# LSTM sweeps: zero sweep moved into the computation of z, candidate gate's sum moved to ScalarE and GpSimd

**Profile.** How to read it: one execution, slowest core, us unless ns; L and a number is a source line. 1 busy time by engine, 2 the same in 40 slices (tenths; PEclk the granted TensorE clock), 3 DMA queues, 4 the chain that set the end, 5 groups by cost and what they waited for, 6 DMA issues and landing times.

```text
span 1060.6 us, 14915 instructions
## 1 busy us (share of the span) xinstructions
PE 950.7 (90%) x4981; PEld 553.4 (52%) x4981; DVE 622.6 (59%) x1094; ACT 444.2 (42%) x873; POOL 307.4 (29%) x478
## 2 busy tenths in 40 slices
PE   3799899999999999999945999999998889998774
PEld 1445344555444444444733566677775557765443
DVE  5967756300222332222338999943349997568997
ACT  7635342000320001222257666722236664347785
POOL 2422121000220000000036555522225554555552
PEclk9999999999999999999976999999999999999997
DMA  8000010000040000011153000000000000000003
GB/s 262 1 0 1 1 50 2 1 1 1 0 160 1 1 0 30 20 40 40 30 243 145 1 1 2 1 1 1 2 1 1 2 1 1 2 1 2 1 1 98
DMA packets 10709, 30.34 MB, mean 29 GB/s; under 512 B 916, under 2 KB 1104, under 8 KB 10385
## 3 DMA queue, kind: packets, MB, share of 16 engines
q1 hardware_dynamic: 10641, 29.43, 8.0%
HBM read 16.62 MB, written 12.80 MB: 28 GB/s over the span
## 4 chain that ended last, share of the span: by engine, by line
PE 66%; DVE 17%; ACT 7%; issue 4%; POOL 4%; DMA 0%; DVEq 0%; SPq 0%; POOLq 0%; ACTq 0%
PE ps L788 21%; PE ps L768 13%; DVE arena L1235 8%; PE ps L586 7%; PE ps L719 6%; PE ps L700 6%; DVE arena L1248 5%; PE ps L601 3%; PE ps L724 3%; PE ps L707 3%; PE ps L637 3%; ACT arena L968 3%; POOL arena L536 2%; POOL arena L553 2%; ACT arena L969 1%
## 5 line engine op out<-in xcount | busy, mean ns | idle before, releaser
L788 PE MATMUL ps<-arena 128*128 128x312 bf16 (+1 forms) x3072 | 431.1, 297 | 67.5 <-DVE arena L1235 39.0
L788 PEld LDWEIGHTS ps<-arena 128*128 128x128 bf16 x3072 | 290.0, 97 | 208.7 <-DVE arena L1235 74.6
L536 POOL TENSOR_TENSOR arena<-arena 128x313 f32<-128x313 f32 (+1 forms) x160 | 121.3, 758 | 488.8 <-ACT arena L969 488.8
L1235 DVE TENSOR_TENSOR arena<-arena,ps 128x1252 f32<-128x1252 f32 (+1 forms) x144 | 206.6, 1435 | 85.8 <-PE ps L788 85.7
L968 ACT ACTIVATE arena<-arena 128x939 f32<-128x939 f32 (+1 forms) x160 | 157.5, 984 | 191.8 <-DVE arena L1235 191.8
L1248 DVE TENSOR_TENSOR_SCAN arena<-arena 128x313 f32<-128x313 f32 (+1 forms) x160 | 159.2, 995 | 11.5 <-POOL arena L536 11.5
L768 PE MATMUL ps<-arena 128*128 128x512 f32 (+1 forms) x384 | 134.6, 512 | 0.0
L768 PEld LDWEIGHTS ps<-arena 128*128 128x128 f32 x384 | 72.3, 189 | 61.3 <-issue 61.1
L1088 DVE TENSOR_SCALAR arena<-arena 125x500 bf16<-125x500 int16 x208 | 71.7, 345 | 26.4 <-PE ps L637 23.8
L979 ACT ACTIVATE arena<-arena 128x313 f32<-128x313 f32 (+1 forms) x160 | 72.8, 455 | 19.2 <-DVE arena L1248 18.5
L586 PE MATMUL ps<-arena 128*125 128x512 f32 x160 | 72.8, 612 | 1.6 <-ACT arena L875 1.3
(11 more groups left out here) (154 smaller groups left out, 736.9 us busy)
## 6 DMA issues: line engine op xcount, KB each, us to landing
zx_kept<-arena SPq DMA_DIRECT2D x1, 10000.0 KB, 26.1
arena<-in_L_gnn_w SPq DMA_DIRECT2D x4, 1024.0 KB, 12.6
arena<-in_x SPq DMA_DIRECT2D x5, 448.0 KB
out<-arena SPq DMA_DIRECT2D x10, 224.0 KB
arena<-in_L_gnn_fc_w SPq DMA_DIRECT2D x1, 1024.0 KB, 11.4
arena<-in_L_ffn_W_f SPq DMA_DIRECT2D x1, 1024.0 KB, 5.5
arena<-in_L_ffn_W_i SPq DMA_DIRECT2D x1, 1024.0 KB, 8.9
arena<-in_L_ffn_W_o SPq DMA_DIRECT2D x1, 1024.0 KB, 10.8
```

The lines of the kernel that those rows point to most:

```text
L536: nc.gpsimd.tensor_tensor(g[:, 1, :], g[:, 1, :], g[:, 3, :], ALU.mult).then_inc(ig_ready, 1)
L788: mm = nc.tensor.matmul(ps[:, 4 * (n % 2) + q, 0:w], w_part[part][:, k, q, j * P:(j + 1) * P], oper[sw.source][:, k, a:a + w], start=(part ...
L1235: nc.vector.tensor_tensor(z if sw.keep else g, z, ps[:, half:half + 4, 0:w], ALU.add)\
```

**Timings so far.**

- median of 3 runs: 1063.3 us (1062.31 to 1063.73)
- profiled execution, its own time: 1062.3 us
- its span: 1060.6 us
- granted TensorE clock, mean: 0.975
- TensorE matmul busy: 950.7 us, 90%, 4981 instructions
- VectorE busy: 622.6 us, 59%
- ScalarE busy: 444.2 us, 42%
- GpSimd busy: 307.4 us, 29%
- chain that ended last: PE 66%, DVE 17%, ACT 7%, issue 4%, POOL 4%

**Task.**

```
x = x + gnn(layernorm(x))        # two graph layers over 20000 edges, N = 1250 rows, D = 512
x = x + lstm(layernorm(x))       # one sequence of N = 1250 steps

# lstm, step t, with [x_t, h_{t-1}] @ W + b for each gate
f, i, o = sigmoid(z_f), sigmoid(z_i), sigmoid(z_o)
c_tilde = tanh(z_c)
c_t = f * c_{t-1} + i * c_tilde
h_t = o * tanh(c_t)
```

**Change tried.** The products of z are ordered by chunk of features instead of by column block, and the units of sweep 0 stand between them: each of ScalarE, VectorE and GpSimd works on a unit as soon as its part of z is out. Sweep 0 has gate and cell buffers of its own, which lie where the residual x is; x is therefore stored to DRAM ahead of it and loaded back after it. The weights of z are loaded in four parts, one for each chunk, and the pieces of the recurrent weights pass through two slots instead of three.

In plain sweeps VectorE adds z to three gates. ScalarE copies the candidate gate's sum of unit n+1 from PSUM to SBUF, between the sigmoid and the tanh of unit n, and GpSimd adds z to it in SBUF, after the two multiplications that it had.

```diff
@@ -166,17 +168,22 @@
...
-        gates_at = SPLIT_AT + 3 * OPN
-        cells_at = gates_at + LIVE * 4 * WIN
+        FIRST_LIVE = 3
+        oper_at = SPLIT_AT + LIVE * WIN
+        gates_at = oper_at + 3 * OPN
         BASE_AT = W_AT + HALF - K * N
-        assert cells_at + LIVE * WIN <= BASE_AT
-        oper = [region(SPLIT_AT + n * OPN, OPN).bitcast(BF16).rearrange("p (k n) -> p k n", k=K) for n in range(3)]
+        assert gates_at + LIVE * 4 * WIN <= BASE_AT and FIRST_LIVE * 5 * WIN <= T * D
+        assert oper_at + (K - 1) * (N + 2) // 2 <= WX_AT + K * D + D
+        oper = [region(oper_at + n * OPN, OPN).bitcast(BF16).rearrange("p (k n) -> p k n", k=K) for n in range(3)]
...
@@ -310,7 +322,7 @@
         def all_of(stage, n):
             return [(stage, i) for i in range(n)]

-        X_LATE = 2
+        X_LATE = 4
         Z_FREE = 4
         CONSTS = 14
         PIECES = {0: all_of("bias", 1) + all_of("fct", K), 1: [("xT", t) for t in range(T // 2)],
@@ -349,8 +361,22 @@
             LAST_STAGES += [("agg2", t), ("x2T", t - 1)]
         LAST_STAGES += all_of("z", X_LATE) + [("x2T", T - 1)] + all_of("z", G * B)[X_LATE:]
         later = itertools.cycle(range(BANKS))
-        for product in (all_of("agg1", K * B) + all_of("y2", T) + LAST_STAGES + all_of("out", T) + all_of("again", T)):
+        for product in all_of("agg1", K * B) + all_of("y2", T):
             put(product, next(later))
+        later = itertools.cycle((4, 5, 6, 7, 0, 1, 2, 3))
+        assert (len(LAST_STAGES) + 4) % BANKS == 0
+        for product in LAST_STAGES + all_of("out", T) + all_of("again", T):
+            put(product, next(later))
+
+        def z_product(i):
+
+            j, n, g = i // (4 * B), i // 4 % B, i % 4
+            return j, n, g, *NBLK[n]
+
+        def z_before(i):
+
+            j, a, w = span_of(i)
+            return j * 4 * B + 4 * ((a + w - 1) // BANK + 1)

         def bank(stage, i):
             return ps[:, place[stage, i][0], :]
@@ -410,16 +436,30 @@
         KEEP_SECOND = 7
         LAST = len(SWEEPS) - 1

-        def all_sweeps(eng, unit, steps, before=None):
+        def gate_of(n):
+            return first_gate[n % FIRST_LIVE] if n < U else gate[n % LIVE]
+
+        def cell_of(n):
+            return first_cells[n % FIRST_LIVE] if n < U else cells[n % LIVE]
+
+        def all_sweeps(eng, unit, steps, before=None, before_first=None):

             before = before or {}
             for at in range(len(SWEEPS) * U + max(steps)):
+                if at < U and before_first:
+                    before_first(at)
                 if at % U == 0 and at // U in before:
                     before[at // U]()
                 for k in steps:
                     n = at - k
                     if 0 <= n < len(SWEEPS) * U:
                         unit(n, n // U, SWEEPS[n // U], n % U, k)
+
+        def is_plain(n):
+            return 0 <= n < len(SWEEPS) * U and bool(SWEEPS[n // U].parts) and not SWEEPS[n // U].keep
+
+        def plain_upto(n):
+            return sum(is_plain(m) for m in range(n + 1))

         def span_of(i):

@@ -449,8 +489,16 @@
             sp.dma_start(b2_rows, b_2.partition_broadcast(R)).then_inc(b2_in, 16)

             wait_first(sp, "y2", T)
-            for g, w in enumerate((W_f, W_i, W_o, W_c)):
-                sp.dma_start(wx[:, :, g, :], w[0:D, :].rearrange("(k p) d -> p k d", p=P)).then_inc(wx_in, 16)
+            sp.wait_ge(part3_ready, 2 * T)
+            for j in range(K):
+                for g, w in enumerate((W_f, W_i, W_o, W_c)):
+                    sp.dma_start(wx[:, j, :, g, :], w[0:D, j * P:(j + 1) * P].rearrange("(k p) d -> p k d", p=P))\
+                        .then_inc(wx_in[j], 16)
+
+            for t in range(T):
+                sp.wait_ge(res2_biased, t + 1)
+                for a, b in ROWS_SPLIT:
+                    sp.dma_start(x_kept[a:b, t, :], xr[a:b, t, :]).then_inc(x_saved, 16)

             wait_emptied(sp, "x2T", T - 1)
             for n in range(K * 4):
@@ -462,6 +510,10 @@

             wait_first(sp, "z", G * B)
             sp.dma_start(zx_kept, region(ROWS_AT, G * N)).then_inc(zx_saved, 16)
+            sp.wait_ge(x_saved, 16 * T * len(ROWS_SPLIT))
+            sp.wait_ge(oper_ready, U)
+            for a, b in ROWS_SPLIT:
+                sp.dma_start(xr[a:b, :, :], x_kept[a:b, :, :]).then_inc(x_back, 16)
             sp.wait_ge(zx_saved, 16)

             out_v = out.rearrange("(t p) d -> p t d", p=R)
@@ -530,7 +582,13 @@
             def unit(n, s, sw, i, k):

                 j, a, w = span_of(i)
-                g = gate[n % LIVE][:, :, 0:w]
+                g = gate_of(n)[:, :, 0:w]
+                if k == -1:
+                    if is_plain(n):
+                        pool.wait_ge(tilde_taken, plain_upto(n))
+                        nc.gpsimd.tensor_tensor(g[:, 3, :], g[:, 3, :], z4[:, 3, j, a:a + w], ALU.add)\
+                            .then_inc(tilde_ready, 1)
+                    return
                 if k == 0:
                     pool.wait_ge(unit_gated, 2 * n + 2)
                     nc.gpsimd.tensor_tensor(g[:, 1, :], g[:, 1, :], g[:, 3, :], ALU.mult).then_inc(ig_ready, 1)
@@ -552,14 +610,16 @@
...
-            pool.wait_ge(started, 3)
-            all_sweeps(pool, unit, (0, 1))
+            all_sweeps(pool, unit, (0, 1, -1))
@@ -755,18 +815,17 @@
                 if stage == "x2T":
                     turn_late(t)
                     continue
-                if t == 0:
-                    pe.wait_ge(wx_in, 16 * 4)
-                n, g = t // G, t % G
-                a, w = NBLK[n]
-                if g == 0:
+                j, n, g, a, w = z_product(t)
+                if n == 0 and g == 0:
+                    pe.wait_ge(wx_in[j], 16 * 4)
+                if j == 0 and g == 0:

                     for m in range((a + w - 1) // R + 1):
                         wait_emptied(pe, "x2T", m)
                 wait_bank(pe, "z", t)
                 for k in range(K):
-                    mm = nc.tensor.matmul(bank("z", t)[:, 0:w], wx[:, k, g // K, (g % K) * P:(g % K + 1) * P],
-                                          xT[:, k, a:a + w], start=(k == 0), stop=(k == K - 1))
+                    mm = nc.tensor.matmul(bank("z", t)[:, 0:w], wx[:, j, k, g, :], xT[:, k, a:a + w],
+                                          start=(k == 0), stop=(k == K - 1))
                 fill(mm, "z", t)

             def unit(n, s, sw, i, _):
@@ -780,6 +839,12 @@
                 done = s * U + i % Q + 1 if sw.frozen else n + 1

                 pe.wait_ge(z_added, n + 1 - U)
+                if is_plain(n - 2):
+                    pe.wait_ge(tilde_taken, plain_upto(n - 2))
+                if n < U + 2:
+
+                    for b in range(4):
+                        wait_emptied(pe, "z", G * B - 8 + 4 * (n - U) + b)
                 for late in range(2):
                     pe.wait_ge(oper_ready, done - Q * (2 - late))
                     for q in range(4):
@@ -793,11 +858,11 @@
                 mm.then_inc(unit_summed, 1)

             pe.wait_ge(low_ready, 4 * K)
-            pe.wait_ge(started, 3)
-            wait_first(pe, "z", G * B)
-            all_sweeps(pe, unit, (0,))
+            pe.wait_ge(started, 2)
+            all_sweeps(pe, unit, (0,), {KEEP_FIRST + 1: lambda: pe.wait_ge(started, 4)})

             pe.wait_ge(z_added, LAST * U + 2)
+            pe.wait_ge(tilde_taken, plain_upto(len(SWEEPS) * U - 1))
...
@@ -929,43 +994,68 @@

             def z_out(i):

-                n, g = i // G, i % G
-                a, w = NBLK[n]
+                j, n, g, a, w = z_product(i)
+                row = g * K + j
                 wait_filled(act, "z", i)
-                empty(nc.scalar.activation(zT[:, g, a:a + w], bank("z", i)[:, 0:w], ACT.Identity,
-                                           bias=bias[:, 3 * K + g:3 * K + g + 1]), "z", i)
+                empty(nc.scalar.activation(zT[:, row, a:a + w], bank("z", i)[:, 0:w], ACT.Identity,
+                                           bias=bias[:, 3 * K + row:3 * K + row + 1]), "z", i)

             root_of(0)
             for t in range(1, T):
                 root_of(t)
                 x_out(t - 1)
-            m = 0
-            for i in range(0, G * B, 2):
-                if i == X_LATE:
-                    x_out(T - 1)
-                z_out(i)
-                if i < Z_FREE:
-                    continue
-
-                if m < 4 * K:
-                    act.wait_ge(piece_in[m % SLOTS], 16 * (m // SLOTS + 1))
-                    nc.scalar.copy(w_part[0][:, m // 4, m % 4, :], split[m % SLOTS]).then_inc(high_ready, 1)
-                if 1 <= m <= 4 * K:
-                    second_split(m - 1)
-                m += 1
+
+            def z_until(at):
+
+                for i in range(z_before(at - 1) if at % U else 0, z_before(at), 2):
+                    if i == X_LATE:
+                        x_out(T - 1)
+                    z_out(i)
```

(169 more changed lines are left out.)

**Predicted.** The prediction took VectorE to pace the plain sweeps before the change and a ring through GpSimd's addition, 2.7 us a unit, after it. It summed 1063.3 - 28 (sweep 0) + 13 (sweeps 1 to 3) = 1048 us, between 1032 and 1070.

**After the run.** Slower: a run takes 3.2% more time than it did.

The changed kernel takes 1095.64 us (median of 4 runs, 1094.67 to 1099.51) against 1062.8 us before: 1.0319 times the time, 95% interval 1.0289 to 1.0349. It is slower, by 33 us. The span of the profiled execution went from 1060.6 to 1094.2 us.

The account below looks back on a forecast made before the run.

Parts of the forecast that it names:

- Sweep 0: Between the end of z and VectorE's first sum: sweep 0 fits inside z, first sum some 5 us after z, about 28 us less.
- The ring: Plain sweeps: candidate's tanh, two GpSimd multiplications and its addition make 2.7 us a unit; sweeps 1 to 3 lose 13 us.
- this meeting: GpSimd's three operations meet VectorE's scan, which takes 1.25 us beside a multiplication; may cost a few us more.
- The prediction's own case for slower: Scans and additions hold each other up inside the ring: plain units take 3.0 us, kernel 1080 us; slower had chance 0.15.
- The later plain sweeps: Sweeps 5, 6, 8 and 9: their 64 units, at 2.73 us a unit, stay about where they are.
- VectorE as the bound: Plain sweeps: VectorE sets the pace, busy 60.00 of 60 us in sweeps 1 to 3; its sum falls from 1.43 to 1.08 us.

**Why the prediction was wrong.**

It had said 1048 us, faster by 15; the kernel takes 1095.6 us and is slower by 33.

**Main cause.** GpSimd's new addition, with the waits around it, costs about 63 us: without it the kernel took 1032.7 us (one run), with it 1095.6. It costs in two ways. In sweeps 1 to 3 it closes a ring with the candidate's tanh (tanh, two multiplications, addition, next tanh) in which the scan on VectorE also holds the addition back, so that it takes 1.24 to 1.35 us instead of 0.74. With the same operations and only GpSimd's order turned, so that the addition comes first, these sweeps took 130.9 us instead of 157.5 and the kernel 1071.1 us. In the later plain sweeps (5, 6, 8 and 9) it meets VectorE's subtraction, which then takes 1.0 to 1.1 us instead of 0.49. With the addition put first the subtraction was back at 0.49, but additions, multiplications and scans held each other instead, and sweeps 5 and 6 took 103.9 us against 102.2 in the changed kernel and 88.9 before.

**Sweep 0: right.** The prediction took 28 us off for hiding sweep 0 behind z. With this part alone the kernel took 1032.2 us against 1060.9, 28.7 us less. The size is in part luck: the first sum came 2.2 us behind z and not 5, which won 30.1 us there, and the last two sweeps and the end took 1 us more.

**The ring: found, but under-sized.** The prediction named the ring of tanh, multiplications and addition, and summed it from durations without contention to 2.7 us a unit, 13 us in sweeps 1 to 3. The ring measured 3.20 to 3.32 us. The missing 0.5 to 0.6 us is the scan's hold on the addition: the scan is released by the first multiplication, waits for the second, and then stands ahead of the addition at every unit. The prediction said that this meeting "may cost a few us more" and put nothing for it into its sum. It is 0.5 to 0.6 us on each of 48 units, and sweeps 1 to 3 lost 36.7 us in place of 13. With the scan made to wait until the addition was done, the addition took 0.73 to 0.86 us and the kernel 1085.3 us instead of 1095.6. The prediction's own case for slower, at 3.0 us a unit and 1080 us, was this mechanism, and it got a chance of 0.15.

**The later plain sweeps: wrong.** They were to stay about where they were. They lost 13.3 us (sweeps 5 and 6) and 16.2 us (sweeps 8 and 9 and the end). The step that failed is this term of the sum: the prediction put the 64 units at nothing without a reason (its ring of 2.7 us lay just below the 2.73 us a unit that it had read there), and left out that in these sweeps VectorE has a subtraction too, which reads SBUF twice and is released at the same moment as the addition. For 0.33 us saved on the sum the loop over two units pays 0.53 us at the subtraction, 0.21 at the first multiplication and 0.30 for the copy.

**VectorE as the bound: half the truth.** It was busy 60 of 60 us in sweeps 1 to 3, and from this the prediction read that its sum sets the pace. With the sum a quarter shorter and no addition on GpSimd, the pace stayed at 2.45 us a unit. A ring over two units was as long as VectorE's busy time: sum, sigmoid, tanh, multiplication, scan, 4.90 us. The copy on ScalarE went into that ring (0.29 us) and took back what the shorter sum gave (0.33). Part of the 60 busy us was waiting, too: a scan took 1.11 to 1.25 us there, held behind a multiplication, and 0.81 us where nothing ran beside it (the first scan of sweep 0, at 545.02 us). So the 60 us were not all work of VectorE's own. What the shorter sum and the copy make together is nothing: without GpSimd's addition the kernel took 1032.7 us, and with the sum of four gates and no copy 1032.2.

On the meetings of the two engines the Trainium skill, page "SBUF — State Buffer", section "Who interferes with whom", says that a VectorE instruction with two SBUF inputs contends with a GpSimd instruction that reads SBUF, and that one with at most one SBUF input, outside the modes that use two ports, doesn't. The traces agree in both directions: the scan (0.8 us alone, up to 1.33) and the subtraction (0.49 alone, up to 1.13), with both inputs in SBUF, wait behind GpSimd, and GpSimd's addition waits behind the scan (0.74 alone, up to 1.35 us), while the sum, with one input in PSUM, takes 1.10 us beside a running addition as without one.

**What to carry to other kernels.**

An operation that is moved to an engine with idle time must be placed in that engine's order before it is costed: write down the ring that it closes, with every wait on it, and compare the ring with the pace; an engine's idle share says nothing about it. Between VectorE and GpSimd, add for each pair that is released at the same moment the time by which one holds the other, and put it on the path if it recurs at every unit. And an engine that is busy 100% of the time may have a ring of equal length beside it, and a part of its busy time may be waiting for another engine inside an instruction: compare the duration of each of its instructions with one that ran by itself. Before its work is cut, look for what would pace the loop next, and see whether the cut puts something (here a copy) into that ring.

**What the runs showed of the hardware.**

In these kernels VectorE's scan and subtraction, with two inputs in SBUF, and GpSimd's multiplications and additions take turns rather than share: the one that comes second waits for most of the first one's operation and then runs at its full speed. A scan that started 0.08 us after a multiplication took 1.32 us instead of about 0.8, while the multiplication kept its 0.74, and the addition that became ready during the scan took 1.35 instead of 0.74. In sweeps 1 to 3 of the kernel before and of the changed one, every scan that began during the second multiplication ended 0.66 or 0.67 us after that multiplication's end, whether it began 0.08 or 0.30 us after the multiplication's start. Because of this, a wait added to the scan and nothing else made the kernel faster, from 1095.6 to 1085.3 us (1.0319 and 1.0234 times before). An order that keeps two such operations apart can be worth more than an early start.
